# Adding the attention mask to a bias row in two halves of 512 keys

### Which function is being tuned?

```python
scores = jnp.einsum('bhqd,bhkd->bhqk', q / math.sqrt(HEAD_DIM), k)
scores = scores + attention_bias            # (4, 16, 1024, 1024), float32
scores = jnp.where(src_mask, -jnp.inf, scores.astype(jnp.float32))
probs = jax.nn.softmax(scores, axis=-1).astype(v.dtype)
ctx = jnp.einsum('bhqk,bhkd->bhqd', probs, v)
```

### Which lines change?

GpSimd's add of 1024 keys becomes two adds of 512 keys, and each of them counts up the semaphore. VectorE's maximum over the first half waits for the first add of its row, and the maximum over the second half for the second one. The waits for all adds are scaled to twice the count.

```diff
                 pool.wait_ge(bias_loaded[s % RING], 16 * (s // RING + 1))
-                pool.tensor_tensor(row[s % RING][:], row[s % RING][:], maskneg[:, un % NT, :], ALU.add).then_inc(mask_added, 1)
+                for half in range(2):
+                    keys = slice(half * CH, (half + 1) * CH)
+                    pool.tensor_tensor(row[s % RING][:, keys], row[s % RING][:, keys], maskneg[:, un % NT, keys], ALU.add).then_inc(mask_added, 1)
...
                 dve.wait_ge(qk_done, g + 1)
                 if half == 0:
-                    dve.wait_ge(mask_added, s + 1)
+                    dve.wait_ge(mask_added, 2 * s + 1)
                     dve.tensor_tensor_reduce(row[s % RING][:, keys], ps_s[j][:], row[s % RING][:, keys], -1.0, 3.0e38, ALU.add,
                                              ALU.min, half_max[:, j:j + 1]).then_inc(half_done, 1)
                 else:
                     dve.wait_ge(half_done, s + 1)
+                    dve.wait_ge(mask_added, 2 * s + 2)
...
-                dve.wait_ge(mask_added, STEPS)
+                dve.wait_ge(mask_added, 2 * STEPS)
```

### What did one profiled run look like?

How to read it: one execution, slowest core, us unless ns; L and a number is a source line. 1 busy time by engine, 2 the same in 40 slices (tenths; PEclk the granted TensorE clock), 3 DMA queues, 4 the chain that set the end, 5 groups by cost and what they waited for, 6 DMA issues and landing times.

```text
span 376.1 us, 7578 instructions; the slowest of 8 cores (370.3 to 376.1 us)
## 1 busy us (share of the span) xinstructions
PE 330.6 (88%) x2935; PEld 256.1 (68%) x2935; DVE 234.8 (62%) x553; ACT 210.8 (56%) x374; POOL 168.5 (45%) x103
## 2 busy tenths in 40 slices
PE   7599879897999999799998899894948999999992
PEld 7276657675777777477766567774837888888881
DVE  5484585667767878557788985553233456655547
ACT  4166643574877888547888864664014544553420
POOL 1018996366687899948872791025070000000000
PEclk9799998998999999879999989997875999999997
DMA  6999800563577765536779803002110133220002
GB/s 191 327 346 341 277 3 0 178 214 114 176 200 243 210 201 209 169 113 203 199 259 259 309 11 113 2 13 101 56 57 2 56 112 112 64 105 2 0 0 112
DMA packets 15011, 53.20 MB, mean 141 GB/s; under 512 B 1920, under 2 KB 1920, under 8 KB 14720
## 3 DMA queue, kind: packets, MB, share of 16 engines
q1 hardware_dynamic: 14976, 52.72, 43.6%
HBM read 51.67 MB, written 1.05 MB: 140 GB/s over the span
## 4 chain that ended last, share of the span: by engine, by line
PE 65%; DMA 8%; DVE 8%; issue 8%; POOL 5%; ACT 3%; SPq 2%; DVEq 0%; ACTq 0%; POOLq 0%
PE ps_pT L436 13%; PE ps_s L575 11%; PE ps_x L390 8%; PE ps_ctx L459 6%; PE ps_pT L566 6%; PE ps_s L427 6%; DMA row<-in_bias 5%; PE ps_x L566 3%; DMA ada<-in_W_ada 3%; PE ps_ctx L566 3%; PE ps_ctx L400 3%; POOL row L358 2%; PE ps_x L400 2%; PE ps_x L480 1%; POOL w_part L348 1%
## 5 line engine op out<-in xcount | busy, mean ns | idle before, releaser
L358 POOL TENSOR_TENSOR row<-row,maskneg 128x1024 f32<-128x1024 f32 x64 | 138.3, 2180 | 48.3 <-DMA row<-in_bias 46.6
L436 PE MATMUL ps_pT<-ident,row 128*128 128x128 f32 x512 | 74.2, 286 | 6.5 <-DVE probT L607 4.6
L1007 ACT ACTIVATE row<-row,negmax 128x1024 f32<-128x1024 f32 x64 | 73.4, 1148 | 11.1 <-DVE negmax L770 10.5
L436 PEld LDWEIGHTS ps_pT<-ident,row 128*128 128x128 f32 x512 | 56.2, 143 | 24.5 <-issue 16.2
L607 ACT COPY probT<-ps_pT 128x512 f32<-128x512 f32 x80 | 45.3, 584 | 34.5 <-PE ps_pT L436 33.0
L770 DVE CUSTOM_DVE_ANT_0 row<-ps_s,row,half_max 128x512 f32<-128x512 f32 x64 | 44.8, 738 | 10.9 <-PE ps_s L427 10.9
L766 DVE CUSTOM_DVE_ANT_0 row<-ps_s,row 128x512 f32<-128x512 f32 x64 | 41.3, 684 | 11.8 <-PE ps_s L427 11.8
L575 PE MATMUL ps_s<-w_part,u 128*128 128x512 f32 x192 | 45.9, 389 | 0.0
L390 PE MATMUL ps_x<-xT,wqk 128*128 128x512 f32 x132 | 39.1, 429 | 2.7 <-POOL wqk L337 2.4
L575 PEld LDWEIGHTS ps_s<-w_part,u 128*128 128x128 f32 x192 | 35.9, 188 | 7.4
L607 DVE COPY probT<-ps_pT 128x512 f32<-128x512 f32 x48 | 33.0, 687 | 8.8 <-PE ps_pT L436 8.2
(11 more groups left out here) (138 smaller groups left out, 412.9 us busy)
## 6 DMA issues: line engine op xcount, KB each, us to landing
row<-in_bias SPq DMA_DIRECT2D x64, 512.0 KB, 4.5
w_raw<-in_W SPq DMA_DIRECT2D x16, 512.0 KB, 3.4
xin<-in_x SPq DMA_DIRECT2D x4, 512.0 KB, 9.6
ada<-in_W_ada SPq DMA_DIRECT2D x4, 512.0 KB, 9.7
wqk_raw<-in_wqk SPq DMA_DIRECT2D x4, 512.0 KB, 7.0
wv_raw<-in_Wv SPq DMA_DIRECT2D x1, 1024.0 KB, 18.1
wo_raw<-in_Wo SPq DMA_DIRECT2D x1, 1024.0 KB, 9.7
out<-out_sb SPq DMA_DIRECT2D x4, 256.0 KB, 2.1
```

The costliest lines, as they stand in the source:

```text
L358: pool.tensor_tensor(row[s % RING][:], row[s % RING][:], maskneg[:, un % NT, :], ALU.add).then_inc(mask_added, 1)
L436: tr = pe.transpose(ps_pT[half][:, m * P:(m + 1) * P], row[s % RING][:, kt * P:(kt + 1) * P], ident[:])
L1007: act.activation(row[s % RING][:], row[s % RING][:], ACT.Exp, scale=-1.0, bias=negmax[:, s:s + 1], accum_out=rowsum[:, un % 2, j:j + 1]).t ...
```

### How fast was the old version?

| what | before |
|---|---|
| time, median of 2 runs | 377.8 us (376.82 to 378.79) |
| time of the profiled execution | 377.83 us |
| its span on the slowest core (all: 370.3 to 376.1) | 376.1 us |
| TensorE busy | 330.6 us (88%) |
| VectorE busy | 234.8 us (62%) |
| ScalarE busy | 210.8 us (56%) |
| GpSimd busy | 168.5 us (45%) |
| chain that ended last: TensorE, DMA, VectorE, GpSimd | 65%, 8%, 8%, 5% |
| GpSimd idle before mask adds, until a bias row had landed | 46.6 us, 26 times |

### What happened to the run time?

New time over old: 0.9886, so faster.

The kernel with the change takes 0.9886 of the time before (95% interval 0.9856 to 0.9916), about 4.3 us less. Its profiled execution took 371.72 us against 377.83 us.

The account below looks back on a forecast made before the run. From 36 to 224 us TensorE was taken to pace the attention stage, with VectorE's maxima almost never held by the mask adds. Sum: 377.8 - 3.5 (shorter holds) + 0.5 (GpSimd's weight split) = 374.8 us, range 371.5 to 378.6.

Parts of the forecast that it names:

- the hold: A VectorE SBUF-to-SBUF subtraction seems held until GpSimd's running mask add ends; half-length adds shrink such a hold by up to 1.1 us.
- five holds, 3.5 us: Five held VectorE subtractions on the chain, about 1.0 us each, 5 us at most; counted as 3.5 us gained.
- At 49 us the two: L694 at 51.7 us and the query split before it: two of the five holds, about 1.0 us gained each.
- The hold at 84 us: The 1.62 us without a releaser inside the split at 84 us: one of five holds, about 1.0 us gained.
- The two at 212 and 224 us: Two slow VectorE subtractions, 2.41 and 2.04 us beside mask adds: about 1.0 us gained each.
- 0.5 us lost before GpSimd's weight split: About 0.5 us more ahead of the GpSimd split TensorE waits for at 156 us, since two mask adds precede it.
- VectorE's additional wait: The extra wait costs a few hundredths of a us in each stage where the maxima release TensorE.
- The rival, 380.0 us: GpSimd, nearly 10 us per four rows, can't catch up after late bias loads; holds double; end 380.0 us; no separate chance.

### Why was the prediction right, and which of its terms were mis-sized?

The forecast was 374.8 us, 3.0 us less, from VectorE's subtractions being held for shorter GpSimd adds, against a loss of 0.5 us. The ratio of 0.9886 makes about 4.3 us less. That the number came so near is in part luck: on the mean core of the profiled executions the gain was 6.00 us, twice the forecast, chiefly by a term that the sum lacked, and in the time, which goes by the slowest core, part of it is lost again.

**The main cause.** Two weight splits of VectorE at about 49 us, subtractions with both operands in SBUF, stand ahead of the first maxima. Each was held for a whole mask add of GpSimd and took 2.65 us; with half adds they take about 1.6 us. TensorE's wait for these maxima shrinks from 2.67 to 0.62 us and its clock stays high, which shortens this one stage by 4.13 us on the mean core. With whole adds kept in the first 13 rows, and halves in all the others, the gain was gone (1.0019); with whole adds everywhere, and only a gap in GpSimd's work for these two splits, it was there in full (0.9895).

**Right: the hold.** That a split waits for the add that runs was read from 0.58 us beside an idle GpSimd against 2.41 us beside adds, and the runs confirm it. "SBUF — State Buffer" in the Trainium skill states it as a rule: a VectorE instruction with two SBUF inputs contends with a GpSimd instruction that reads SBUF, while one with at most one SBUF input, outside the two-port modes, doesn't (section "Who interferes with whom"), and of two that contend the second to issue blocks fully until the first finishes (section "Summary: rules for kernel authors"). The trace agrees at this place in both halves: 2.65 us for the splits, 0.684 us for maxima with one operand in PSUM beside the same adds.

**Mis-sized: five holds, 3.5 us.** They were priced as holds alone. At 49 us the two were worth 2.1 us, as priced. Missing was what the stop does to TensorE: after idling 2.67 us it ran the next matmuls at the lower granted clock. Filling the same wait with 20 useless transposes, the holds untouched, won 2.05 us in the stage and brought the kernel to 0.9941 of its time. So the term had a second part as large as the first. The hold at 84 us gave 1.06 us, as priced, but with part of it on two of eight cores only, whose stage took 15.0 and 15.2 us before (none over 12.72 after). The two at 212 and 224 us were priced too high: their whole stretch took 0.68 us less instead of 2, and that is within its scatter. There the bias rows come late, GpSimd adds without a pause from 205 to 220 us, and the chain after the change runs through those adds.

**Mis-sized: 0.5 us lost before GpSimd's weight split.** TensorE's wait for it (at 155 to 159 us before, 150 to 153 after) was 2.4 to 4.2 us on the eight cores before and 2.7 to 3.5 us after; that stretch, 138 to 187 us, took 46.7 us before and 46.6 after on the mean core. Nothing was lost. Nor does VectorE's additional wait show in the ratio: with the adds halved but only one wait for them in each row, as before, it was 0.9888.

**The rival, 380.0 us.** A GpSimd that can't catch up was to make holds more frequent. Its busy time did rise by 9.1 us, and once, with the adds halved and one wait in each row, a split was held for 9 us. It cost nothing that the ratio shows. But the ratio leaves out the executions with one core far above the rest, and those became frequent with half adds in the later rows (the counts are given under "The slowest core" below), so this rival isn't refuted for them.

### What carries over to other kernels?

Before an engine's work is cut finer for the sake of a wait, look at what shares a resource with it: here the finer wait was worth nothing that the ratio shows, and the shorter instruction 4 us. List the VectorE instructions whose time varies between identical ones (0.68 to 2.65 us), find which stand ahead of TensorE, and give them a gap; a wait of GpSimd in one place did as much in the ratio as 64 more adds, and without the far-out slowest cores that came with them. And when a stop of TensorE is priced, look at the matmuls behind it: this one of 2.67 us cost 2.05 us more through the clock, on the mean core.

### What did the runs show of the hardware?

**A hold can outlast many adds.** With the adds halved and both waited for ahead of a row's first maximum, one core of eight (377.3 us; the others 365.4 to 372.9) had this VectorE split and these GpSimd adds beside it:

```profile
124.88 9.12 DVE L690 SCALAR_TENSOR_TENSOR wqk<-wqk_raw,wqk 128x512 fp32r<-128x512 f32 x1 [1.00 <-ACT wqk L935]
133.93 0.74 DVE L772 CUSTOM_DVE_ANT_0 row<-ps_s,row,half_max 128x512 f32<-128x512 f32 x1
```

```profile
130.08 1.16 POOL L360 TENSOR_TENSOR row<-row,maskneg 128x512 f32<-128x512 f32 x1
131.19 1.16 POOL L360 TENSOR_TENSOR row<-row,maskneg 128x512 f32<-128x512 f32 x1
132.30 1.16 POOL L360 TENSOR_TENSOR row<-row,maskneg 128x512 f32<-128x512 f32 x1
```

Seven adds (the last three are shown) and a small subtraction start during the split and none is stretched: VectorE got in only once GpSimd had run out of work, at 133.4 us. TensorE waited 7.9 us for what came behind the split. So the rule of "SBUF — State Buffer" in the Trainium skill (section "Summary: rules for kernel authors"), that the second blocks until the first finishes, isn't an upper bound where GpSimd's instructions follow each other closely: here it was eight of them. This was seen once; of the 72 splits of attention weights by VectorE behind 40 us in the kernel before, on eight cores, none took over 2.71 us.

**The slowest core.** The median core was at 368.3 us with the change, 371.2 us with only the first 13 rows halved and 374.1 us before, so beside the early halves the later ones gain about 3 us on a typical core; alone they gained 0.7 us (373.4 us). The ratios, which go by the slowest core, are 0.9886 with the change and 0.9898 with the first rows only. Where later rows are halved the slowest core stands out more often: over 7 us above the median core in 10 of 24 executions of the change, 3 of 10 with one wait in each row and 2 of 8 with only the later rows halved, but in none of 7 with the first rows halved, none of 10 with whole adds and the gap, none of 9 with TensorE's wait filled, and 1 of 42 of the kernel before. The medians of the time itself over the same executions say what that costs: 377.0 us with the change and 378.7 us with one wait in each row, but 375.7 us with the first rows halved and 375.3 us with the gap, against 379.7 us before (378.74 us in the change's own comparison). By these medians the change gains 1.7 us, while the gap and the early halves keep the 4 us that their ratios say. Only one of these cores was seen in a trace, the one with the hold of 9.12 us; whether such holds lie behind the others wasn't shown.

**The clock after a short stop.** A wait of 2.67 us was enough on core 3 of the kernel before to bring the stretch behind it to a mean granted clock of 0.93, that is partly at 1.2 instead of 2.4 GHz; its twelve matmuls took 4.60 us, and 5.28 us on core 5, where the mean was 0.84 and 0.82. After a wait of 0.62 us they took 3.02 us. It wasn't so each time: with whole adds in the first 13 rows and halves in the others, one core waited 2.68 us at the same place, and the matmuls behind took 3.00 us. "TensorE: Matmul & The Clock Gate" in the Trainium skill (section "What's actually happening") describes the low level as the default that activity releases, and the filled wait agrees: with useless transposes in it the clock stayed at 1.00.
